# The first value product moved ahead of the third quad's query and key product on TensorE

### What is the reference?

```python
q, k, v = split(x @ Wqkv)                 # 16 heads of 64
q = l2norm(q) * qs ; k = l2norm(k) * ksc
q = q * cos * scale + rotate_half(q) * sin * scale
k = k * cos / scale + rotate_half(k) * sin / scale
sim = (q @ k.T) * 8, masked to a window of 32
out = softmax(sim) @ v
x = out @ Wo                              # then layer norm and feed-forward
```

### Which lines change?

In the TensorE program of a layer, `values(l, 0)` is called before `queries_keys(l, 2)` instead of after it. Nothing else is changed: the same instructions, banks, semaphores and waits.

```diff
                 first_keys(l)
                 first_queries(l)
                 queries_keys(l, 1)
+                values(l, 0)
                 queries_keys(l, 2)
-                values(l, 0)
                 values(l, 1)
                 masks(l, 0)
                 turn_qk(l, 0)
```

### What does the profiler show before the change?

How to read it: one execution, slowest core, us unless ns; L and a number is a source line. 1 busy time by engine, 2 the same in 40 slices (tenths; PEclk the granted TensorE clock), 3 DMA queues, 4 the chain that set the end, 5 groups by cost and what they waited for, 6 DMA issues and landing times.

```text
span 292.0 us, 4732 instructions; the slowest of 8 cores (288.7 to 292.0 us)
## 1 busy us (share of the span) xinstructions
PE 265.0 (91%) x1661; PEld 171.1 (59%) x1661; DVE 168.1 (58%) x498; ACT 177.3 (61%) x503; POOL 89.4 (31%) x163
## 2 busy tenths in 40 slices
PE   8987978889899979779999999999999999999996
PEld 3654554557667655335764586467547655854574
DVE  2334334343443533569838964995599379748952
ACT  1333535366666761137956875697579468956871
POOL 1222313231230310137205610660173047105700
PEclk9999999999999999999999999999999999999999
DMA  5999991003434000000005000500140041000000
GB/s 110 293 339 323 297 314 72 0 6 143 144 144 146 0 2 1 0 2 0 1 2 218 1 2 0 218 3 0 51 167 3 0 169 52 1 2 1 0 3 9
DMA packets 4924, 23.66 MB, mean 81 GB/s; under 512 B 930, under 2 KB 2082, under 8 KB 3363
## 3 DMA queue, kind: packets, MB, share of 16 engines
q1 hardware_dynamic: 4900, 23.36, 24.0%
HBM read 23.29 MB, written 0.07 MB: 80 GB/s over the span
## 4 chain that ended last, share of the span: by engine, by line
PE 65%; DVE 16%; issue 6%; ACT 6%; POOL 5%; DMA 1%; POOLq 0%; SPq 0%; DVEq 0%; ACTq 0%
PE ps L281 8%; PE ps L453 7%; PE ps L481 5%; PE ps L509 5%; PE ps L443 4%; PE ps L574 3%; PE ps L346 3%; PE ps L459 3%; POOL ln_r L1026 3%; PE ps L275 3%; PE ps L312 3%; PE ps L351 3%; PE ps L289 2%; DVE xn L770 2%; PE ps L325 2%
## 5 line engine op out<-in xcount | busy, mean ns | idle before, releaser
L281 PE MATMUL ps<-zeros_h 128*128 128x512 bf16 x228 | 64.5, 397 | 1.7 <-DVE zeros_h L807 1.0
L1026 POOL TENSOR_TENSOR ln_r<-mv,minus_half 128x1 f32<-128x1 f32 x25 | 13.9, 555 | 106.2 <-DVE mv L768 106.2
L281 PEld LDWEIGHTS ps<-zeros_h 128*128 128x128 bf16 x228 | 21.5, 103 | 19.9 <-issue 3.3
L1078 POOL TENSOR_TENSOR wf<-wf 128x512 f32<-128x512 f32 (+1 forms) x30 | 31.7, 1058 | 3.4 <-DVE wf L918 2.5
L509 PE MATMUL ps<-pt,w 128*128 128x128 f32 x192 | 25.0, 278 | 0.0
L453 PE MATMUL ps<-wvo,xs 128*128 128x512 f32 x48 | 24.2, 606 | 0.0
L509 PEld LDWEIGHTS ps<-pt,w 128*128 128x128 f32 x192 | 22.8, 192 | 1.1 <-DVE pt L948 1.1
L909 DVE TENSOR_TENSOR wf<-ps,tabs 128x512 f32<-128x512 f32 x36 | 23.0, 679 | 0.0
L800 DVE TENSOR_TENSOR yy<-act,ps 128x128 f32<-128x128 f32 x16 | 4.6, 288 | 31.2 <-ACT act L619 20.9
L933 DVE TENSOR_REDUCE ps<-ps 128x2 f32<-128x256 f32 x48 | 18.3, 425 | 5.1 <-PE ps L481 5.1
L443 PE MATMUL ps<-w,xs 128*128 128x512 f32 x36 | 19.0, 610 | 2.0 <-DVE wf L918 2.0
(11 more groups left out here) (196 smaller groups left out, 576.0 us busy)
## 6 DMA issues: line engine op xcount, KB each, us to landing
w<-in_w_dram SPq DMA_DIRECT2D x6, 1557.0 KB, 8.2
wf<-in_wf_dram SPq DMA_DIRECT2D x6, 1024.0 KB, 5.0
w<-in_w_dram SPq DMA_DIRECT2D x7, 768.0 KB, 15.0
w<-in_w_dram SPq DMA_DIRECT2D x1, 512.0 KB, 6.1
qks<-in_qk_scale_dram SPq DMA_DIRECT2D x1, 384.0 KB, 21.2
cst<-in_consts_dram SPq DMA_DIRECT2D x1, 320.0 KB, 7.2
w<-in_w_dram SPq DMA_DIRECT2D x2, 64.0 KB, 2.9
w<-in_w_dram SPq DMA_DIRECT2D x1, 128.0 KB, 3.0
```

The source lines that it names most:

```text
L281: pe.matmul(ps[bank][:, :].rearrange("p (h t) -> p h t", h=4), zeros_h[:, :], zeros_h[:, :].unsqueeze(1).to_broadcast([128, 4, 128]), star ...
L1026: pool.tensor_tensor(ln_r[:, :], mv[:, 1:2], minus_half[:, :], ALU.pow).then_inc(sem("ln_rstd"), 1)
L1078: pool.tensor_tensor(a, a, b[:, :, ::-1, :], ALU.add).then_inc(by("added", of), 1)
```

### How long did it take before?

| | us |
|---|---|
| median of 3 runs | 293.22 (293.13 to 295.7) |
| the profiled execution's own time | 293.75 |
| its span on the slowest core (core 6) | 292.0 |
| TensorE matmul busy | 265.0 (91%) |
| ScalarE busy | 177.3 (61%) |
| VectorE busy | 168.1 (58%) |
| GpSimd busy | 89.4 (31%) |

### What happened to the run time?

The edit cost 4.5% of the run time.

The changed kernel takes 307.27 us (median of 5 runs, 305.3 to 308.45) where the kernel before takes 293.55 us (median of 5). The ratio is 1.0448, with a 95% interval of 1.0401 to 1.0496: slower by 4 to 5%. Ratios leave out a run in which one half of the chip (cores 0 to 3, or 4 to 7) was over 1% longer than the other at a lower clock, or which was over 1.5% above the fastest of its kernel. Here that is the changed kernel's run at 305.97 us, in which cores 2 and 3 kept the full clock, and one of the kernel before at 308.99 us, for which no clock is on record.

What follows compares the result with a forecast made beforehand. The prediction took TensorE to set the pace where the change acts. A gain of 0.47 us per layer, times six layers, made 2.8 us off the time before, hence 290.4 us, with a range of 289.6 to 292.0.

Steps and rivals of the forecast that it cites:

- the closed hole: Ahead of the third quad's product: 0.30 us idle filled by the moved product, so first transposes could start 0.56 us sooner.
- TensorE sets the pace at the head of a layer: From the second query and key product to the second quad's scores, TensorE runs almost without a break.
- the hole is worth more than its idle time: First transposes: start at 186.11 instead of 186.63, a gain of 0.52 us, against 0.30 us of idle time.
- the refill of a pipe: At the hole: the gain of 0.56 us exceeds the 0.30 idle because the pipe isn't refilled after it.
- the chain of waits of before: Waits in the kernel before; the one hole awaits VectorE reading the first keys out of bank 1.
- What survives to the end of the layer: Gain left at each layer's end: 0.47 us, possibly 0.3 to 0.55; times six layers, 2.8 us.
- The way to the other side: Third quad's product ends 0.3 us later, delaying ScalarE's fetches and scores: 295.0 us; slower by over 1% had chance 0.04.

### Why was the prediction wrong?

**The main cause.** The prediction said 290.4 us (289.6 to 292.0) and gave slower by over 1% a chance of 0.04; the kernel took 307.27 us. Without the hole, the wide float32 products at the head of the first layer run on all cores without any lighter stretch between them, and TensorE's granted clock falls to 0.81 of full speed about 5 us after that head begins. It comes back only at about 291.3 us, near the end. From the head of the first layer on that makes the kernel 13.86 us longer. Shown: with the product in its new place and a hole of 0.59 us put behind it in the first layer, no core lost its clock (294.17 us); with the new order in the first layer alone the kernel took 306.79 us; with it in all layers but the first 291.91 us. A core doesn't fall every time, but in each of the 16 runs with the new order and real data in the first layer at least one pair of cores did, and the slowest core sets the time.

**The step that failed** is the one that took the sum of the order as the sum of the kernel: it priced the closed hole at the clock of the rows before, full in every slice, and never asked whether the clock would stay so. Left at nothing, that term came to some 16.8 us: 307.27 us, against 290.46 for the same order at full clock, with the moved product made of zeros. The page of before shows a full clock in every slice and so no warning. What there was is one hint in the program: TensorE runs 228 matmuls of zeros in it from a helper named `keep_clock`. That one of the five runs of before took 308.99 us came only with the result.

**TensorE sets the pace at the head of a layer, and the hole is worth more than its idle time.** This held in the amount. The prediction had 0.52 us gained at the first transposes of the first four heads, against 0.30 of idle time. On a core at full clock 0.51 us were gained there in the third layer (4.21 to 3.70 us), and 0.52 from the head of the first layer to its transposes (5.31 to 4.79), before the clock fell. That the rest beyond the idle time is the refill of a pipe is the prediction's reading; no run tests it. Loosely read was the chain of waits of before, in which TensorE was said to run almost without a break: ahead of the third quad's product it goes for 1.5 us through ScalarE and VectorE.

```profile
182.19 0.39 ACT w L653
182.60 0.42 DVE ss L916
183.02 0.67 DVE wf L918 x2
183.69 0.04 issue
183.74 1.13 PE ps L443 x2
```

The moved product fills part of that wait.

**What survives to the end of the layer.** The prediction took 0.47 us per layer. At full clock a layer takes 26.65 us in place of 27.12, 0.47 us less. Six layers were to give 2.8 us; with the moved product made of zeros, and the clock therefore full, the kernel took 290.46 us, 2.9 us less than the old order with the same zeros (293.35). So the gain is real and was sized well. Some of it is still there under the loss: at the reduced clock a layer takes 29.76 us in the new order (119.05 / 4) and 30.06 in the old one (four layers of the run with the new order in the first layer alone, 273.06 - 152.81 = 120.25 us).

**The way to the other side** was named wrongly. The prediction feared that the third quad's product, ending 0.3 us later, would hold up ScalarE, for 295.0 us. At full clock no such delay reached the end of a layer, which became 0.47 us shorter; the clock, which took the time to 307.27 us, was not among its rivals.

**Not busy time, but data.** With two matmuls of zeros in the old order's hole TensorE shows no idle time there, and the kernel took 293.32 us at full clock. With the changed order and zeros streamed in the first value product alone, no pair of 24 lost its clock (290.46 us), where on the same chip the new order with real data, in the first layer alone, cost 9 of 24 pairs theirs. The Trainium skill, in its page "TensorE: Matmul & The Clock Gate", section "Seeing it yourself", tells of a peak-current limiter that takes a whole die to 13/16 of the full clock once three of its cores run dense matmuls, and says that all-zero operands don't trip it. The level agrees (13/16 is 0.8125, the rows show 0.81), and so does the part of the data. That the whole die falls does not: here the cores fell in pairs. Nor did dense matmuls on all cores suffice: the kernel before, with TensorE busy for 91% of the span, kept its clock in all 53 runs beside the experiments. In both the measurement decides. That it is current that the chip measures is the page's word; no run here measured a current.

**What stays open** is why the head of the first layer is special. Ahead of it lies a light stretch: in the kernel before TensorE is busy for 6.15 of the 9.00 us from 118 to 127 us, much of that with zeros, while ahead of the sixth layer it is busy for 8.99 of 9.30 us (253.5 to 262.8). A step from light to heavy work on all cores at once would fit, but no run changed that stretch, and the cause is only argued. Open too is what about the hole matters: a hole or zeros both break the run of products and leave less heavy work in the head, and no run separates the two. Only holes right ahead of the third quad's product were tried.

### What carries over to other kernels?

Where a kernel on all cores fills TensorE with wide float32 products of real data, a small hole in them may be what keeps the clock: 0.46 us of idle time, or two small products of zeros in its place, at the head of one layer kept off a loss of 13.86 us here. Read the granted clock of every core, in every layer, before the engine rows; the same matmuls with longer means are its sign. An improvement that closes such a hole is best tried stage by stage, since one stage can hold the whole loss: on one chip the new order took 291.91 us in all but the first of six layers and 307.26 in all six, where the kernel before took 293.89.

### What did the runs show of the hardware?

- The clock fell in pairs of cores (0 and 1, 2 and 3, 4 and 5, 6 and 7). In the 16 timed runs of kernels with the new order in the first layer and real data, 39 of 64 pairs fell, and never one core of a pair without the other. One fallen pair sets the time of the kernel: 306.5 to 308.5 us in the three runs of the first layer alone in which only cores 4 and 5 fell.
- Once lost, the clock stays lost for long under work that doesn't lose it by itself: at 0.81 through layers two to five in the old order, under which no core had a mean below 0.98 in the 53 runs of the kernel before beside the experiments.
- The fall also came without the change, but rarely: one run of 58 of the kernel before took 308.99 us (its clock isn't on record), and one of ten with the new order in the last layer alone took 312.02 us at mean clocks down to 0.85.
- It came back at about 291.3 us in the changed kernel and at 289.9 us in core 3 of the run with the first layer alone, in the middle of the last layer's work in both, with TensorE as busy as before it. On all 16 fallen cores that have a trace the low stretch lasted 158.6 to 161.1 us (worked out from the granted clock in windows of 0.5 us), in the old order as in the new, and the same to 0.05 us within a pair. So it may end after a time and not by what runs; but as all fell at the same place of the program, no run separates the two.
- How readily pairs fall differs from one set of runs to the next: 19 of 20 pairs in the first five runs of the changed kernel, 11 of 20 in the later five, 9 of 24 with the new order in the first layer alone. Whether the chip makes that difference was not separated. The median time of the two sets of five is nearly the same (307.27 and 307.26 us), as the slowest core sets it.
